# Softmax shift from 64-row products: two heads' maximum matmuls issued as a pair, one VectorE pass over both

### What is the reference?

```python
x = x + jnp.tanh(g_xattn[0]) * _L0_xattn_ref(_layernorm(x), ctx_1024, ctx_1024, Wq, Wk, Wv, Wo)

def _L0_xattn_ref(q, k, v, Wq, Wk, Wv, Wo):
    Q = jnp.einsum('bsm,hmd->bhsd', q, Wq)
    K = jnp.einsum('bsm,hmd->bhsd', k, Wk)
    V = jnp.einsum('bsm,hmd->bhsd', v, Wv)
    scores = jnp.einsum('bhsd,bhtd->bhst', Q, K) / jnp.sqrt(64)
    A = jax.nn.softmax(scores, axis=-1)
    O = jnp.einsum('bhst,bhtd->bhsd', A, V)
    return Ocat @ Wo            # Ocat: O with the heads side by side

x = x + jnp.tanh(g_ffn[0]) * _L0_ffn_ref(_layernorm(x), w_gate, w_up, w_down)   # quantised
```

### Which lines change?

A unit becomes one query tile and one key piece of both heads: two matmuls of 64 rows (the high parts alone, head 0 in partitions 0 to 63, head 1 in 64 to 127) into the two banks of `mb`, and one VectorE reduction over 128x2x400. The shift is now the maximum of the high-part product alone. A chunk has 16 units. In the main loop there is one pair of banks, so a unit waits for the reduction of the unit before it; in the prologue three pairs are used in turn. In a step the first unit stands behind the desk piece and ahead of the values, the others behind the values; none stands between the score matmuls any more.

```diff
-UNITS = 2 * (TOK // CHUNKS) * len(MPIECES)
+UNITS = (TOK // CHUNKS) * len(MPIECES)
...
-WITHIN_M = {5: "Q1", 11: "V0", 17: "V1", 23: "V2", 29: "V3"}
+WITHIN_M = {2: "Q1", 5: "V0", 8: "V1", 11: "V2", 14: "V3"}
...
-UNITS_AT = [2, 4, 4, 0, 1, 3, 2, 2, 4, 3, 2, 2, 3]
-UNITS_LAST_AT = [3, 4, 3, 0, 2, 2, 2, 1, 4, 4, 2, 2, 3]
+UNITS_AT = [1, 2, 2, 0, 1, 1, 1, 1, 2, 1, 1, 1, 2]
+UNITS_LAST_AT = [2, 2, 1, 0, 1, 1, 1, 1, 2, 1, 1, 1, 2]
 LEAD = 2
-AHEAD = (2, 6, 2)
...
-        mring = [mb[:, 0:CHUNK], mb[:, CHUNK:]] + quad
+        mring = [mb, sc[0], sc[1]]
...
             def unit_max(g, n, deep):
-                bank = mring[(g * UNITS + n) % 6] if deep else mring[n % 2]
-                h, j, u = n // (UNITS // 2), n % (UNITS // 2) // 4, n % 4
+                pair = mring[(g * UNITS + n) % 3] if deep else mb
+                j, u = n // len(MPIECES), n % len(MPIECES)
...
-                nc.vector.tensor_reduce(mx[:, h, j, u:u + 1], bank[:, 0:MPIECES[u][1]], AX.X, ALU.max)\
-                  .then_inc(max_free, 1)
+                nc.vector.tensor_reduce(mx[:, :, j, u], pair[:, :].rearrange("p (h k) -> p h k", h=2)[:, :, 0:MPIECES[u][1]],
+                                        AX.X, ALU.max).then_inc(max_free, 1)
...
-                    for n in units[:AHEAD[2]]:
+                    for n in units[:1]:
                         unit_max(p * CHUNKS + chunk, n, False)
                     if i:
                         add(p, i - 1)
...
-                    for n in units[AHEAD[2]:]:
+                    for n in units[1:]:
                         unit_max(p * CHUNKS + chunk, n, False)
...
             def unit_scores(q, c, n, b, deep):
...
-                if deep and c * UNITS + n >= 6:
-                    pe.wait_ge(max_free, c * UNITS + n - 5)
+                if deep and c * UNITS + n >= 3:
+                    pe.wait_ge(max_free, c * UNITS + n - 2)
                 if not deep:
-                    pe.wait_ge(max_free, q * (CHUNKS * UNITS) + (c * UNITS + n - 1))
+                    pe.wait_ge(max_free, q * (CHUNKS * UNITS) + (c * UNITS + n))
                 k0, w = MPIECES[u]
-                mm(bank[:, 0:w], q_hl[b][h][:, j * P:(j + 1) * P], k_hh[b][h][:, k0:k0 + w])\
-                    .then_inc(max_full, 1)
+                for h in range(2):
+                    own = slice(h * D, (h + 1) * D)
+                    last = mm(pair[:, h * CHUNK:h * CHUNK + w], q_hm[b][h][own, j * P:(j + 1) * P],
+                              k_hh[b][h][own, k0:k0 + w])
+                last.then_inc(max_full, 1)
...
                     last = mm(dst, k_l1[b][h][0:deep, t * P:t * P + rows], q_hm[b][h][0:deep, qs], False, True)
-                    if h == 0:
-                        between()
                 last.then_inc(sc_full, 1)
...
-                    def between():
-                        for n in units[:1]:
-                            unit_scores(*ahead, n, ub, False)
-
-                    scores(p, i, b, between)
-                    for n in units[1:AHEAD[0]]:
-                        unit_scores(*ahead, n, ub, False)
+                    scores(p, i, b)
                     name = desk_order(first, last).get(i)
                     if name:
                         desk_piece(p, name, 1 - b)
-                    for n in units[AHEAD[0]:AHEAD[1]]:
+                    for n in units[:1]:
                         unit_scores(*ahead, n, ub, False)
                     if i:
                         values(p, i - 1, b)
-                    for n in units[AHEAD[1]:]:
+                    for n in units[1:]:
                         unit_scores(*ahead, n, ub, False)
```

More of the change, by code:

```diff
@@ L1055, in unit_scores, with scores @@
             def unit_scores(q, c, n, b, deep):
[L1057 to L1061, removed]
-                if deep and c * UNITS + n >= 6:
-                    pe.wait_ge(max_free, c * UNITS + n - 5)
+                pair = mring[(c * UNITS + n) % 3] if deep else mb
+                j, u = c * 4 + n // len(MPIECES), n % len(MPIECES)
+                if n == 0:
+                    pe.wait_ge(lo_ready, q * 16 + 2 * (len(BEFORE_M) + c))
+                if deep and c * UNITS + n >= 3:
+                    pe.wait_ge(max_free, c * UNITS + n - 2)
                 if not deep:
-                    pe.wait_ge(max_free, q * (CHUNKS * UNITS) + (c * UNITS + n - 1))
+                    pe.wait_ge(max_free, q * (CHUNKS * UNITS) + (c * UNITS + n))
                 k0, w = MPIECES[u]
-                mm(bank[:, 0:w], q_hl[b][h][:, j * P:(j + 1) * P], k_hh[b][h][:, k0:k0 + w])\
-                    .then_inc(max_full, 1)
-            def scores(p, i, b, between):
+                for h in range(2):
[3 more added lines that the diff above has]
+                last.then_inc(max_full, 1)
+            def scores(p, i, b):
                 c, t = i // TT, i % TT
```

### What does the profiler show before the change?

The page is one execution under the profiler, slowest core; times in us unless marked ns, Lnnn a source line. Parts: engine busy times, 40 slices in busy tenths (PEclk is TensorE's granted clock), DMA queues, the critical chain, the costliest instruction groups (busy, mean ns, idle before and its releaser), DMA issues.

```text
span 1652.8 us, 21502 instructions
## 1 busy us (share of the span) xinstructions
PE 1503.9 (91%) x6064; PEld 823.2 (50%) x6064; DVE 1312.4 (79%) x2039; ACT 754.5 (46%) x969; POOL 909.1 (55%) x546
## 2 busy tenths in 40 slices
PE   6999999999999999999999999999999889869429
PEld 4544554455545544455445444554455444347317
DVE  6678788788878788878888788888788888776982
ACT  5445445544545354535453445444543223425740
POOL 4666556565756466656665566556665445510250
PEclk8999999999999999999999999999999989969759
DMA  3000000000000000000000000000001000000001
GB/s 104 10 1 1 1 10 4 1 1 11 4 1 1 12 4 1 1 1 13 1 1 1 13 4 1 1 11 4 1 1 39 4 1 0 1 20 1 0 0 51
DMA packets 24459, 14.02 MB, mean 8 GB/s; under 512 B 13962, under 2 KB 24076, under 8 KB 24332
## 3 DMA queue, kind: packets, MB, share of 16 engines
q1 hardware_dynamic: 24332, 12.53, 2.7%
HBM read 10.29 MB, written 2.10 MB: 7 GB/s over the span
## 4 chain that ended last, share of the span: by engine, by line
PE 69%; DVE 19%; issue 7%; ACT 3%; POOL 1%; DVEq 1%; DMA 0%; SPq 0%; ACTq 0%; POOLq 0%
PE scores L977 26%; PE ob L977 20%; PE mb L977 12%; PE desk L977 11%; DVE mx L725 5%; DVE rden L773 4%; DVE psum_p L747 4%; DVE lanes L857 1%; DVE gate L931 1%; DVE psum_p L743 1%; DVE o_sb L776 1%; DVE up L907 0%; PE scores L994 0%; ACT k_hh L546 0%; POOL gate L508 0%
## 5 line engine op out<-in xcount | busy, mean ns | idle before, releaser
L455 POOL TENSOR_TENSOR psum_p<-psum_p,ring 128x768 f32<-128x768 f32 (+1 forms) x352 | 647.8, 1840 | 326.3 <-ACT ring L600 307.0
L725 DVE TENSOR_REDUCE mx<-mb 128x1 f32<-128x400 f32 x1000 | 553.1, 568 | 246.9 <-PE mb L977 228.4
L600 ACT ACTIVATE ring<-scores 128x1024 f32<-128x1024 f32 (+1 forms) x416 | 424.9, 1022 | 649.8 <-PE scores L977 645.8
L977 PE MATMUL ob<-ring,v_pair 128*64 128x512 f32 (+1 forms) x1664 | 456.1, 628 | 1.0 <-ACT ring L600 0.9
L977 PE MATMUL mb<-k_hh,q_hl 128*128 128x400 f32 x1000 | 378.9, 394 | 44.9 <-DVE mx L725 42.5
L977 PE MATMUL scores<-q_hl,k_hh 128*128 128x512 f32 (+1 forms) x832 | 375.0, 451 | 8.0 <-issue 4.9
L977 PEld LDWEIGHTS scores<-q_hl,k_hh 128*128 128x128 f32 (+1 forms) x832 | 156.5, 188 | 364.1 <-issue 211.6
L977 PE MATMUL scores<-q_hm,k_l 65*128 65x512 f32 (+1 forms) x832 | 333.8, 401 | 0.0
L747 DVE TENSOR_TENSOR psum_p<-psum_p,ring 128x256 f32<-128x256 f32 (+1 forms) x352 | 294.7, 837 | 0.9 <-ACT ring L600 0.7
L977 PEld LDWEIGHTS mb<-k_hh,q_hl 128*128 128x128 f32 x1000 | 189.8, 194 | 154.8 <-DVE mx L725 105.0
L977 PEld LDWEIGHTS scores<-q_hm,k_l 65*128 65x128 f32 (+1 forms) x832 | 157.6, 189 | 3.6
(11 more groups left out here) (153 smaller groups left out, 1120.4 us busy)
## 6 DMA issues: line engine op xcount, KB each, us to landing
xacc<-in_x SPq DMA_DIRECT2D x4, 512.0 KB, 6.3
out<-xacc SPq DMA_DIRECT2D x4, 512.0 KB, 2.9
v_pair<-in_ctx SPq DMA_DIRECT2D x2, 768.0 KB
w_k<-in_L_xattn_Wk SPq DMA_DIRECT2D x16, 64.0 KB, 2.0
w_q<-in_L_xattn_Wq SPq DMA_DIRECT2D x16, 64.0 KB, 2.1
w_v<-in_L_xattn_Wv SPq DMA_DIRECT2D x16, 64.0 KB, 2.1
w_o<-in_L_xattn_Wo SPq DMA_DIRECT2D x8, 128.0 KB, 2.0
q_hm<-nmT SPq DMA_DIRECT2D x64, 2.0 KB
```

The lines of the kernel that those rows point to most:

```text
L455: nc.gpsimd.tensor_tensor(acc, acc, ring[0:rows, i % RING, SPLIT:], ALU.add)\
L600: nc.scalar.activation(ring[0:rows, i % RING, :], sc[i % 2][0:rows, :], ACT.Exp, scale=SCALE)\
L725: nc.vector.tensor_reduce(mx[:, h, j, u:u + 1], bank[:, 0:MPIECES[u][1]], AX.X, ALU.max)\
L977: return nc.tensor.matmul(out_, lhsT, rhs, start=start, stop=stop)
```

### How fast was the old version?

| | before |
|---|---|
| median of three runs | 1655.44 us |
| span of the profiled execution | 1652.8 us |
| TensorE busy | 1503.9 us (91%) |
| VectorE busy | 1312.4 us (79%) |
| ScalarE busy | 754.5 us (46%) |
| GpSimd busy | 909.1 us (55%) |
| chain of waits, by engine | PE 69%, DVE 19%, issue 7%, ACT 3% |

### What happened to the run time?

The kernel now needs 1.4% more time.

The changed kernel took 1677.47 us (median of four runs, 1675.51 to 1680.66) against 1652.24 us of the kernel before (median of four runs): a ratio of 1.0141, with an interval from 1.0113 to 1.017. It is slower by 1.4%, by this ratio about 23 us.

A forecast was written before the change was run, and what follows sets the result against it. The prediction took TensorE to bound the kernel, with VectorE close behind: 1655 - 92 (overlapped matmuls) + 30 (more waiting), about 1593 us, 8 times in 10 between 1545 and 1665 us.

The forecast's parts named there:

- The 92 us that should leave TensorE: Maximum matmuls on TensorE's path: paired half-row matmuls stream together, a pair costing one unit's 0.18 us; 512 x 0.18 = 92 us less.
- The strongest way to the other side, 1710 us: Second head's weight load keeps the matmuls apart; TensorE saves nothing, waits grow 110 us, half repaid; about 1710 us; slower: 0.22.
- The 30 us of more waiting: TensorE's waits for VectorE's passes over the pair buffer: longer passes, half as many, estimated to add 30 us.
- The sum of waits that was scaled, 147.5 us: TensorE's waits for the maximum passes before the change, 105.0 + 42.5 us; scaled by 0.99/0.568 - 1 to 110 us more.
- The pass of 0.99 us: VectorE's maximum reduction over 800 elements: about 0.99 us each, 507 us in place of 582 us, 75 us less work.
- TensorE bounds, with VectorE close behind: In the steady heads TensorE bounds the kernel; the chain of waits crosses to VectorE only in places.

### Why was the prediction wrong?

The main cause of the 23 us is the buffer. With a pair (the maximum matmuls of both heads) in both banks, TensorE can't fill the next one until VectorE's pass, the reduction of 0.99 us, has emptied them, where before it filled one bank while VectorE emptied the other. Two kernels show it, both with the new places of these matmuls in a step and with products over all 128 rows: the one with two banks in turn took 1654.88 us, the one with a pair and one pass 1695.26 us, +40 us at the same granted clock (0.964 and 0.963). Half rows in place of full ones took 18 us of that back. The new places alone came out even (1654.88 against 1655.71 us), though at a higher granted clock of TensorE (0.964 against 0.951 of 2.4 GHz). By the kernel before's own runs, 1645.56 us at 0.958 and 1662.51 us at 0.948, that is worth an estimated 22 us, and without it the places would have lost about as much.

**The 92 us that should leave TensorE: this term failed.** The argument was that two matmuls on halves of the array's rows stream together, and so a pair costs the path the 0.18 us of one unit (the maximum matmul of one head). They do stream together, 3 ns apart. But a unit's price of 0.18 us was that of a full-row matmul among full-row matmuls, whose weights load while the one ahead streams. A pair on half rows stands between matmuls of other shapes: its weight load starts only with the pair itself, 0.32 us after the last score matmul where a full-row unit follows after 0.23 us, and the matmul behind it starts 0.38 us after it. So a pair costs the chain 0.38 us, as much as two units at 0.18 us each. A kernel in which one half-row matmul stood alone in each unit's place paid the same 0.38 us for one, and took 1876.42 us. Ahead of the values the change of shape thus uses up all that the overlap saves: from the last score matmul to the values it is 0.70 us with half rows and 0.69 us with full ones. Behind the values, where the shape changes anyway, 0.09 us a pair is left. In all, half rows were worth 18 us and not 92.

**The strongest way to the other side, 1710 us, had the right outcome for TensorE and the wrong reason.** It had the second head's weight load keep the two matmuls apart. They were not kept apart; what remained was the price of the change of shape.

**The 30 us of more waiting: near in size, on a wrong footing.** Pair and single pass cost 40 us even where TensorE's own work was left as it was. Two things were missed. The sum of waits that was scaled, 147.5 us of idle matmuls and weight loads, isn't one for one time on the path: with the places alone it was 204.8 us at the same total time. And a hand-off is a round trip: after the end of a pass the next pair starts within 0.06 us, its data reach VectorE 0.49 us later, and the pass takes 0.99 us, about 1.54 us in all. A second pair in a step, which is due 0.38 + 1.01 = 1.39 us after the first one (behind the pair and the values), comes 0.15 us too early even when VectorE is free. The traces show this wait: such a pair starts 0.68 us after the last value matmul, and 0.52 us after it with half of each pass left out or with two banks in turn (medians).

**The 18 us that the halves do give** show in the traces in two ways. Behind the values a pair holds TensorE for 0.38 us in place of 0.47 us; 122 pairs of the trace stand there, so that is about 11 us. And the data are there sooner: from the pair's first matmul to the start of a pass that waits for it are 0.49 us against 0.67 us with full rows, and about 140/362 of 512 pairs, some 198, wait for a pass; 198 x 0.18 = 36 us is then an upper estimate, which holds part of the 11 us. How the 18 us divide was read from the traces, not tried. The granted clock was lower with the halves (0.958 against 0.963), by the same slope an estimated 8 us against them.

**The pass of 0.99 us: right**, 990 ns. Its saving went elsewhere: the passes lost 553.1 - 494.8 = 58 us, but VectorE's adds of the denominators went from 837 to 985 ns, 52 us more. A kernel with the new places alone has the longer adds too (1008 ns), so they belong to the places. The traces show where they get longer: before, 115 of the 352 adds ran with no GpSimd instruction beside them and none of these took more than 0.42 us, while the others took 1.04 us on average. After, 91 stood alone, again within 0.42 us, and the others took 1.18 us. The adds' time beside GpSimd grew from 198.7 to 249.4 us, by 51 us, about as much as the adds themselves. That GpSimd holds them up was not tried by itself.

**Which engine bounds.** "TensorE bounds, with VectorE close behind" was right, but no ground for expecting the gain from TensorE's work alone. With half of each pass left out and the same matmuls, the kernel took 1596.53 us: the passes, their length and the wait for them, were worth more than anything the change did to TensorE.

### What carries over to other kernels?

A matmul on part of the array's rows has two prices: what it streams, and what going to that shape and back costs its neighbours. Take the second from the trace, from the start of the neighbour ahead to the start of the one behind, and group such matmuls so that it is spread over many (longer groups were not tried here). And before two small buffers are merged into one large one for a cheaper pass, write down the round trip of a hand-off (fill, pass, release) beside the distance at which the next fill is issued: half as many waits, each on a longer pass with nothing in reserve, can cost more than the pass saves.

### What did the runs show that was not expected?

- One half-row matmul of 400 columns alone and two of them side by side both hold TensorE for 0.38 us between full-array neighbours, against 0.18 us for one full-row matmul. Two half-row matmuls in a row for the same head, with no change of shape between, start 0.288 us apart (median), as do two full-row ones behind the values.
- A change of shape is in every step of the kernel before, too: the values, on halves of the columns, start 0.27 us after a unit, where a score matmul starts 0.18 us after one.
- The kernel with the new places keeps its time although VectorE's share of the chain rises from 19% to 31%: here the chain's shares told little of what a change in either engine is worth.
